# Attention as one stream of 16 units, one signed table of owners, and square roots on GpSimd

### What does this kernel compute?

```python
def ffn(x, router_w, w1, w2):                  # x: 2048 tokens x 128
    probs = jax.nn.softmax(xf @ router_w.T, axis=-1)
    topv, topi = jax.lax.top_k(probs, 2)
    topv = topv / (topv.sum(axis=-1, keepdims=True) + 1e-09)
    cw = (jax.nn.one_hot(topi, e) * topv[..., None]).sum(axis=1)
    h = jax.nn.gelu(jnp.einsum('td,edh->teh', xf, w1), approximate=False)
    y = jnp.einsum('teh,ehd->ted', h, w2)
    return jnp.einsum('te,ted->td', cw, y)

x = x + 0.5 * ffn(layernorm(x), router_w, w1, w2)
x = x + attention(layernorm(x), Qw, Kw, Vw)    # causal, softmax, one head of 128
x = x + 0.5 * ffn(layernorm(x), router_w, w1, w2)
```

### Which lines change?

Attention becomes one list of 16 units in the order of sequences, on five banks, written out for each engine with the sums, norms and routing of the other tiles placed between the units. The routing table of the first 8 tiles is multiplied after the last unit. A row's owner is one signed number (positive: the token's first expert, negative: its second; rows count from 1, and a spare row 0 is added) in place of two numbers, so one wide product and half the table's columns fall away. The last layer's inverse square roots are computed on GpSimd. ScalarE takes the copies of the values, the second group's norm and the last rows' norm from VectorE and GpSimd. TensorE no longer ends the ninth block ahead of the second table, whose ranks and rows stand beside earlier blocks, and GpSimd issues all final stores behind the last gather. The constants of the last phase (signed owners, unowned rows) are waited for where its first one-hots are made. The inverse square root starts from one multiply-add on the integer view, without the shift. The core of the diff:

```diff
+        LAST_RANKS_BESIDE, LAST_ROWS_BESIDE = 0, 3
+        LAST_PIECES = (0, 0, 2, 2, 3, 3, 4, 5)
...
+            def final_rstd(g):
+
+                var_eps, rstd, newton = (a[:, g * GT:(g + 1) * GT] for a in ln_work)
+                pool.wait_ge(final_moments, g + 1)
+                pool_then(pool.tensor_scalar(var_eps, moments[:, g * GT:(g + 1) * GT, 1], LN_EPS, None, ALU.add))
+                pool_then(pool.tensor_scalar(rstd.bitcast(I32), var_eps.bitcast(I32), -0.5, RSQRT_MAGIC, ALU.mult, ALU.add))
+                for k in range(NEWTON_STEPS):
+                    pool_then(pool.tensor_tensor(newton, rstd, rstd, ALU.mult))
+                    pool_then(pool.tensor_tensor(newton, newton, var_eps, ALU.mult))
+                    pool_then(pool.tensor_scalar(newton, newton, -0.5, 1.5, ALU.mult, ALU.add))
+                    better = pool.tensor_tensor(rstd, rstd, newton, ALU.mult)
+                    if k < NEWTON_STEPS - 1:
+                        pool_then(better)
+                better.then_inc(final_rstd_ready, 1)
+                pool.wait_ge(final_rstd_ready, g + 1)
...
             gather(1)
+            final_rstd(0)
             normalise_rows(2)
-            for n in range(PACKS, sure_end(1)):
+            for n in range(PACKS, sure_end(1) - 2):
                 gather_in(n)
-            normalise_rows(3)
-            for n in range(PACKS, sure_end(1) - 1):
+            final_rstd(1)
+            for n in range(sure_end(1) - 2, sure_end(1)):
+                gather_in(n)
+            for n in range(PACKS, PACKS + EARLY_RETURNS):
                 store_final(n)
             for n in range(sure_end(1), ALL_PACKS):
                 gather_in(n)
-            for n in range(sure_end(1) - 1, ALL_PACKS):
+            for n in range(PACKS + EARLY_RETURNS, ALL_PACKS):
                 store_final(n)
 
 
         @block.scalar
...
+            def last_row_tile(t):
+
+                if not t:
+                    sc.wait_ge(last_mean_scaled, 1)
+                    sc.wait_ge(xn_stored[1], 16)
+                nc.scalar.activation(xn[1][:, t, :], xs[:, GT + t, :], ACT.Identity, bias=offset_mean[:, t:t + 1],
+                                     scale=rstd[:, GT + t:GT + t + 1]).then_inc(last_rows, 1)
 
...
+                copy_nT("last", 0)
+                copy_pT(6)
+                normalise_late(2)
+                copy_pT(7)
+                copy_nT("last", 1)
+                copy_nT("attend", 2)
+                copy_q(2)
+                normalise_late(3)
+                copy_v(2)
+                soften(8)
+                copy_nT("attend", 3)
+                soften(9)
+                copy_pT(8)
...
+                soften(15)
+                copy_pT(15)
+                exp_logits(2)
+                nc.scalar.activation(gelu_of_one[:], ident[:, 0:1], ACT.Gelu)
+                copy_nT("last", 2)
+                copy_nT("last", 3)
...
+                if r == GROUPS:
+                    dve.wait_ge(late_consts, 2 * GROUPS + 1)
+                owner = (token_row if r < GROUPS else signed_row)[g]
                 wide = [P, TOP * GT, n]
                 yield from following(v.tensor_tensor(in_block[:, :, 0:n], any_block_no[:, first:first + n].unsqueeze(1).to_broadcast(wide),
                                                      slot_block[:].rearrange("p k t -> p (k t)").unsqueeze(2).to_broadcast(wide),
                                                      ALU.is_equal))
-                if r >= GROUPS:
-                    v.tensor_tensor(block_rows16[:, :, 1, 0:n], in_block[:, :, 0:n],
-                                    pick_no[:].rearrange("p k t -> p (k t)").unsqueeze(2).to_broadcast(wide), ALU.mult)
-                yield from following(v.tensor_tensor(block_rows16[:, :, 0, 0:n], in_block[:, :, 0:n],
-                                                     token_row[g][:].rearrange("p k t -> p (k t)").unsqueeze(2).to_broadcast(wide),
+                yield from following(v.tensor_tensor(block_rows16[:, :, 0:n], in_block[:, :, 0:n],
+                                                     owner[:].rearrange("p k t -> p (k t)").unsqueeze(2).to_broadcast(wide),
                                                      ALU.mult))
                 yield True
                 for k in range(TOP):
...
 
-            def route_third():
-                yield from pick(2)
-                yield from scale_shifted(2)
-                yield from place_first(2)
-                yield from slots_of_picks(2)
-                yield from experts_of(PHASE_STARTS[1], SURE_BLOCKS, seg_end[:, 0:E], 2)
-                yield True
-                yield from one_hot(2)
+            def table_third():
                 dve.wait_ge(rows_written, 3)
-                yield from following(v.tensor_copy(row_so_far[:].rearrange("p c n -> p (c n)"), row_ps[:, 0:2 * MAX_BLOCKS]))
-                v.tensor_copy(row_in[1][:, 0:SURE_BLOCKS], row_so_far[:, 0, 0:SURE_BLOCKS]).then_inc(rows_known, 1)
-                yield True
-                yield from final_rows_of(row_so_far[:, 0, 0:SURE_BLOCKS], row_so_far[:, 1, 0:SURE_BLOCKS], 0, SURE_BLOCKS)
+                yield from following(v.tensor_copy(row_so_far[:], row_ps[:, 0:MAX_BLOCKS]))
+                sure = row_so_far[:, 0:SURE_BLOCKS]
...
             def route_last():
-                yield from pick(3)
-                yield True
                 yield from place_second(3)
                 yield from slots_of_picks(3)
                 yield from one_hot(3)
+                later_experts = experts_later(1)
+                next(later_experts)
...
+            rest(chain(rstd_of(HALF, HALF), normalise_batch(1)))
+            maxima(0)
+            maxima(1)
+            maxima(2)
+            maxima(3)
+            join(1, 0)
+            finish(0)
+            count_unit(0)
+            join(1, 1)
+            finish(1)
...
+            join(1, 6)
+            join(1, 7)
+            rest(rstd_of(GT + HALF, HALF))
+            rest(scaled_means(HALF, HALF))
+            count_unit(4)
+            count_unit(5)
+            count_unit(6)
+            count_unit(7)
+            moments_ended()
+            maxima(8)
+            maxima(9)
+            rest(pick(2))
+            finish(8)
+            maxima(10)
+            maxima(11)
+            count_unit(8)
+            maxima(12)
+            finish(9)
+            count_unit(9)
+            rest(place_first(2))
+            rest(scale_shifted(2))
+            finish(10)
+            maxima(13)
+            maxima(14)
+            rest(slots_of_picks(2))
+            maxima(15)
+            count_unit(10)
+            rest(one_hot(2))
+            finish(11)
+            finish(12)
+            finish(13)
+            finish(14)
+            finish(15)
+            rest(experts_of(PHASE_STARTS[1], SURE_BLOCKS, seg_end[:, 0:E], 2))
+            rest(table_third())
+            count_unit(11)
+            count_unit(12)
+            count_unit(13)
+            count_unit(14)
+            count_unit(15)
+            moments_ended()
+            rest(pick(3))
+
+            def last_means():
+                dve.wait_ge(final_rstd_ready, GROUPS)
+                v.scalar_tensor_tensor(offset_mean[:], moments[:, GT:TILES, 0], -1.0, rstd[:, GT:TILES],
+                                       ALU.mult, ALU.mult).then_inc(last_mean_scaled, 1)
 
             pieces = route_last()
-            late_gates = chain(scale_shifted(3), gates(2), gates(3))
+            next_part(pieces)
+            last_means()
+            late_gates = chain(scale_shifted(3), gates(2))
...
+            def attend_all():
+                queries(0)
+                score(0)
+                score(1)
+                values(0)
+                score(2)
+                score(3)
+                transpose_probs(0)
+                transpose_probs(1)
+                turn_batch("attend", 1)
+                transpose_probs(2)
+                mix(0)
+                transpose_probs(3)
+                queries(1)
+                mix(1)
+                mix(2)
+                score(4)
+                mix(3)
+                score(5)
+                score(6)
+                score(7)
+                transpose_probs(4)
+                transpose_probs(5)
+                values(1)
+                transpose_probs(6)
+                transpose_probs(7)
+                turn_batch("last", 0)
+                mix(4)
+                mix(5)
+                mix(6)
+                mix(7)
+                turn_batch("last", 1)
+                logits(2)
+                turn_batch("attend", 2)
+                queries(2)
+                score(8)
+                score(9)
+                values(2)
+                score(10)
+                turn_batch("attend", 3)
+                score(11)
+                transpose_probs(8)
+                queries(3)
+                mix(8)
+                transpose_probs(9)
+                score(12)
+                mix(9)
```

(213 more changed lines are left out.)

418 lines of the change are left out of this document (164 added, 254 removed).

### Where does the old version spend its time?

One profiled execution on the slowest core, in us unless ns is written; L12 is line 12 of the kernel. 1 busy time (PEld: TensorE's weight loads), 2 busy tenths in 40 slices (PEclk: granted clock), 3 DMA queues, 4 the chain that ended last, 5 costly groups with the idle time before them and its releaser, 6 DMA issues.

```text
span 291.6 us, 5626 instructions
## 1 busy us (share of the span) xinstructions
PE 222.6 (76%) x1839; PEld 205.2 (70%) x1839; DVE 148.8 (51%) x587; ACT 125.2 (43%) x243; POOL 165.8 (57%) x196
## 2 busy tenths in 40 slices
PE   7439899999999986996385769991899999995000
PEld 7438799899899973675153468891889999995000
DVE  5898663314214574789826976785252111215105
ACT  3146527595466411651032257422476655530000
POOL 4446527777547716760710027947777777777730
PEclk9656999999999997998577999998599999999555
DMA  6992213233622321210010001021212241126325
GB/s 191 360 270 105 59 38 89 79 79 102 79 59 74 92 82 36 57 54 0 2 72 1 0 11 54 20 100 38 56 54 54 53 53 55 53 61 212 99 81 171
DMA packets 21787, 23.37 MB, mean 80 GB/s; under 512 B 3240, under 2 KB 16816, under 8 KB 21760
## 3 DMA queue, kind: packets, MB, share of 16 engines
q1 hardware_dynamic: 16832, 12.72, 14.0%
q0 software_dynamic: 4768, 9.77, 13.7%
q10 hardware_dynamic: 160, 0.53, 0.5%
HBM read 14.75 MB, written 8.26 MB: 79 GB/s over the span
## 4 chain that ended last, share of the span: by engine, by line
PE 36%; POOL 22%; issue 19%; DVE 16%; DMA 5%; ACT 1%; POOLq 0%; DVEq 0%; ACTq 0%
PE bank L1213 14%; PE bank L1227 13%; POOL xb L435 10%; POOL final_rows L457 10%; DVE xs L985 3%; PE bank L1201 2%; DMA xb<-xn_rows,row_in 2%; POOL xn L418 2%; DVE at_row L805 2%; PE bank L1166 1%; DVE xT_pack L938 1%; DMA y_rows<-final_rows 1%; PE bank L1149 1%; DVE stats L642 1%; PE bank L1273 1%
## 5 line engine op out<-in xcount | busy, mean ns | idle before, releaser
L435 POOL DMA_INDIRECT xb<-xn_rows,row_in x78 | 74.1, 951 | 60.8 <-issue 48.4
L1213 PE MATMUL bank<-xT_pack,w_block 128*128 128x128 f32 x624 | 84.8, 281 | 5.1 <-DVE xT_pack L938 5.1
L1213 PEld LDWEIGHTS bank<-xT_pack,w_block 128*128 128x128 f32 x624 | 77.4, 196 | 7.5 <-DVE xT_pack L938 7.5
L1227 PE MATMUL bank<-w_sb,act 128*128 x624 | 81.3, 277 | 0.4 <-ACT act L513 0.4
L1227 PEld LDWEIGHTS bank<-w_sb,act 128*128 128x128 f32 x624 | 75.7, 194 | 0.8 <-issue 0.8
L513 ACT ACTIVATE act<-bank 128x512 f32<-128x512 f32 x78 | 46.7, 598 | 62.9 <-PE bank L1213 62.7
L507 ACT COPY w_block<-w_sb 128x512 f32 x78 | 47.1, 614 | 14.3 <-issue 7.5
L457 POOL DMA_INDIRECT final_rows<-y_last,final_row x39 | 38.9, 997 | 14.4 <-issue 11.3
L938 DVE COPY xT_pack<-bank 128x256 f32<-128x256 f32 (+3 forms) x33 | 15.6, 473 | 57.3 <-PE bank L1201 56.8
L446 POOL DMA_INDIRECT y_rows<-slots_out,slot_of x32 | 30.2, 944 | 21.5 <-DMA slots_out<-yb_pack 12.4
L418 POOL TENSOR_SCALAR xn<-xs,moments,rstd 128x128 f32<-128x128 f32 x24 | 19.1, 806 | 17.6 <-DVE rstd L667 17.6
(11 more groups left out here) (169 smaller groups left out, 239.7 us busy)
## 6 DMA issues: line engine op xcount, KB each, us to landing
w_sb<-in_L_ffn_w SPq DMA_DIRECT2D x8, 512.0 KB, 8.2
y_rows<-final_rows SPq DMA_DIRECT2D x8, 256.0 KB, 4.0
xn_rows<-xn SPq DMA_DIRECT2D x3, 512.0 KB, 2.6
xb<-xn_rows,row_in POOLq DMA_INDIRECT x78, 2.6
xs<-in_L_attn_x SPq DMA_DIRECT2D x4, 256.0 KB, 3.7
out<-xs SPq DMA_DIRECT2D x8, 128.0 KB, 1.8
slots_out<-yb_pack SPq DMA_DIRECT2D x7, 128.0 KB
slots_out<-yb_pack SPq DMA_DIRECT2D x4, 192.0 KB
```

The costliest lines, as they stand in the source:

```text
L435: pool.indirect_dma_start(xb[:, b, :], None, tokens, bass.IndirectOffsetOnAxis(ap=row_in[m][:, b:b + 1], axis=0)).then_inc(x_fetched[n], 16)
L1213: mm = nc.tensor.matmul(h_of(c)[:, q * P:(q + 1) * P], w1_block[c % WIDE_BUFS][:, q * P:(q + 1) * P], xT_pack[n % 2][:, j * P:(j + 1) * P] ...
L1227: mm = nc.tensor.matmul(y_ps[n % 2][:, j * D:(j + 1) * D], act[c % WIDE_BUFS][:, q * P:(q + 1) * P], w2_sb[:, bass.ds(at + q * D, D)], sta ...
```

### How fast was the old version?

| | before |
|---|---|
| time, median of 3 runs | 293.68 us (293.59 to 294.02) |
| the profiled execution | 293.4 us, span 291.6 us |
| TensorE matmul busy | 222.6 us (76%) |
| VectorE busy | 148.8 us (51%) |
| ScalarE busy | 125.2 us (43%) |
| GpSimd busy | 165.8 us (57%) |
| chain that ended last | TensorE 36%, GpSimd 22%, issue 19%, VectorE 16%, DMA 5% |
| first token gather of the last layer | 172.61 us |
| first gather of its later 30 blocks | 201.16 us |
| last indirect store | 278.50 us |

### What did the forecast say?

GpSimd's indirect transfers, one behind the other, were taken to set the time from the last phase's first token gather on; 10.6 us before that gather and 2 us net behind it, summed as 12.2, gave 281.5 us, between 276.5 and 288.

### Faster or slower?

Run time went down by 3.7%.

The changed kernel takes 283.38 us (median of 4 runs, 282.06 to 284.40) against 293.85 us (293.59 to 295.58): ratio 0.963, 95% interval 0.957 to 0.969, so 10.5 us faster. Some executions of a kernel are slow, over 1.5% above its fastest, and ratios are of the others. The profile is of the run of 282.06 us.

A forecast was written before the change was run, and what follows sets the result against it.

The forecast's parts named there:

- The first gather at 162 us, 10.6 us earlier: Attention up to the last phase's first token gather: 162 us instead of 172.6, a gain of 10.6 us.
- The last gather added at about 132 us, then 6 us of sums, roots and statistics, 21 us of VectorE work, a little waiting and the table: Stretch from phase one's last gather, added at about 132 us, to the last phase's first token gather, put at 162.
- The second table 19 us behind the first gather instead of 28.6: Last phase, first token gather to late gathers: 19 us instead of 28.6, with GpSimd's roots at 4 to 5 us.
- Stores moved behind the table cost 7.5 us, so both together give 2 us: Last phase: 69 issues behind the second routing table instead of 63 cost 7.5 us; the earlier table leaves 2 us net gain.
- the mean per transfer: GpSimd's transfers from the late gathers' start at 201.16 us to the store at 278.50: 1.247 us each.
- TensorE's longest wait at the second table before: TensorE is not the limit in the last phase: it waits some 10 us for the second routing table.
- The way to end slower: GpSimd's roots at 0.8 us a step and in-order stalls keep the first gather at 172: about 296 us; slower had 0.06.

### Why was the prediction right, and which of its steps missed?

The main cause of the gain: in the last layer GpSimd issues a list of 9 early gathers, 30 late gathers and 39 stores, almost without idle time up to the end, and this list begins 9.6 us earlier, at 163.02 us instead of 172.61. Its length hardly moved (107.15 us before, 105.30 after). That the list and not TensorE sets the end was shown by leaving out half of the last layer's second product: TensorE ended 11.0 us earlier than in the change's profile of the same rounds, and the kernel took 282.11 us where the change took 281.23.

- *The first gather at 162 us, 10.6 us earlier.* Measured 163.02, 9.6 earlier. The reason given was that the second half cannot start before the first layer's last gather, and that what follows it gets shorter. The traces bear it out: that last gather came 1.26 us later than before, and the second half's first row maximum 4.2 us behind the last sum instead of 19.7. Holding the third sequence's norm back until the last sum made the stretch from the first layer's last product to the first gather 58.4 us long instead of 54.2. Part of that is TensorE's clock: against a run in the change's own order at the same mean clock (0.88, 55.5 us) the early start is worth 2.9 us.
- *The last gather added at about 132 us, then 6 us of sums, roots and statistics, 21 us of VectorE work, a little waiting and the table.* The start was put too early: the last sum ended at 135.36 us. From there to the first gather it took 27.7 us, and VectorE was busy for 21.8 of them. But the amount of its work does not set this stretch one for one: with 5.9 us of it put back ahead of the first gather, that gather came 3.2 us later, 2.0 at the same mean clock. The two parts tested, 2.9 and 2.0 us, leave about half of the 9.6 us not isolated. The clock may hold some of it, as the stretch took 65.4 us at a mean of 0.84 before, and 56.8 at 0.85 in a run of the change's order.
- *The second table 19 us behind the first gather instead of 28.6.* Late gathers began 17.1 us behind it. The root on GpSimd was put at 4 to 5 us; its 14 steps took 4.0.
- *Stores moved behind the table cost 7.5 us, so both together give 2 us.* This step failed as a mechanism, and that its net came out (1.9 us measured) is luck. Late gathers that began 11.4 us sooner behind the first one, less 7.5, would have given 3.9. The sooner late gathers and the later stores are one thing: the list always has 78 transfers, and before, GpSimd filled the wait for the table with six stores and 6.3 us of normalising, which ScalarE now does. By this account moving stores costs nothing by itself; what else stands in the list counts, waits above all. With the stores of three blocks put back ahead of the late gathers, GpSimd waited 3.44 and 2.72 us for results to store, and the list took 108.67 us instead of 105.33, where the step's logic said 3.8 us less.
- *Two rows misread, one sum wrong.* The last store before is issued at 279.76 us, the row after the one that was quoted (278.50); the mean per transfer was 1.268 us, not 1.247. TensorE's longest wait at the second table before was 5.97 us, not some 10. And 10.6 and 2 us add to 12.6, not 12.2: the sum would have been 281.1 us.
- *The way to end slower*, roots of 0.8 us a step: they took 0.28 us a step with the waits. With both put back on VectorE four runs took 278.17 to 285.41 us, the change 280.76 to 283.20 beside them, so whether the move to GpSimd pays is not shown.

The sum said 281.5 us; 283.38 and, timed again, 281.23 were measured.

### What carries over to other kernels?

Where one engine issues a fixed list of transfers up to the end, count the list: its start, its idle time and its length are the time, and in these runs the order inside it mattered only where an item waited. Look for that list in the timeline rather than in the chain of waits, which follows whichever of two nearly tied events came last; a run with half the suspected engine's work tells the two apart at once. The start of such a list is won further back, by beginning the next stage on the parts that are ready instead of behind the last one.

### What did the runs show of the hardware that was not expected?

TensorE's granted clock in the attention moves the whole kernel. The windows of the change timed again, and of the run with both of the last layer's roots put back on VectorE (busy us and instructions of PE, PEld, DVE, ACT and POOL; the clock is the third number from the right):

```profile
120.00:130.00 10.00, 7.68 (x51) 5.99 (x50) 8.72 (x38) 6.29 (x18) 7.61 (x8) 0.93 0.20 52
130.00:140.00 10.00, 8.65 (x42) 6.30 (x41) 7.50 (x42) 3.30 (x7) 1.25 (x6) 0.67 0.03 8
140.00:150.00 10.00, 9.77 (x69) 7.16 (x68) 7.20 (x34) 6.29 (x18) 7.93 (x16) 0.88 0.05 20
```

```profile
120.00:130.00 10.00, 7.68 (x54) 5.99 (x54) 8.72 (x37) 6.24 (x18) 7.62 (x8) 1.00 0.20 52
130.00:140.00 10.00, 8.37 (x53) 5.77 (x51) 9.00 (x52) 4.18 (x9) 0.37 (x1) 1.00 0.03 8
140.00:150.00 10.00, 9.06 (x69) 6.89 (x70) 9.07 (x41) 6.09 (x21) 5.85 (x8) 1.00 0.13 53
```

In both runs TensorE was busy for 7.68 us from 120 to 130 us; in the one it then stayed at 2.4 GHz, in the other it spent part of the next 20 us at 1.2. From the end of the first layer's products to the first gather it took 51.8 us in the run at full clock, in spite of 1.9 us more busy time of VectorE. In four runs whose order and work in that stretch are the change's own it took 54.2 and 54.0 us at a mean clock of 0.91, 55.5 at 0.88 (the run with half the second product) and 56.8 at 0.85 (the run with three stores put back ahead of the late gathers). What decides the clock no run here shows; differences of 2 us in this kernel can't be read from medians alone.

Gathers beside VectorE's wide products take longer. After the change:

```profile
174.72 1.22 POOL L457 DMA_INDIRECT xb<-xn_rows,row_in  x1 [0.30 <-issue]
...
175.85 2.36 DVE L871 TENSOR_TENSOR at_row<-col_no,slot_row 128x1024 f16<-128x1024 f32 x2
176.25 1.65 POOL L457 DMA_INDIRECT xb<-xn_rows,row_in  x1 [0.30 <-issue]
...
178.20 1.61 POOL L457 DMA_INDIRECT xb<-xn_rows,row_in  x1 [0.30 <-issue]
```

With the roots on VectorE these gathers were issued before the one-hots and took 0.94 us each. The Trainium skill, "SBUF — State Buffer", section "Who interferes with whom", says that a VectorE instruction with two SBUF inputs contends with a GpSimd instruction that reads SBUF; the trace agrees in direction, with some 0.7 us more for each of two gathers beside two products of 1.2 us. One store of 3.11 us instead of 0.97 at 255.99 us fell beside 4.29 us of unbroken sums on VectorE; in the run with half the second product, where those sums came in two parts of 2.19 us, no store took more than 1.06. But the sums alone do not cause it: in the run with three stores put back ahead of the late gathers, the stores beside 4.32 us of the same unbroken sums took 0.97 us each. What did is open.
